# The expert stage with its seven possibly empty slots spread between blocks of eight sure slots, loops written out

### What is the reference?

```python
# layer 0: conditional grouped convolution, then a top-2 mixture of 8 experts over the 4096 tokens
h      = conv1d(x, weight, groups=4) + ctx + bias
logits = h @ W_gate + b_gate
top_idx = top_k(logits, 2)
y_all  = relu(einsum("bsd,edh->bseh", h, W_e) + b_e)
x      = x + mean of the two chosen y_all of each token
# layer 1: per-sample mixed 1x1 convolution, then a linear layer with int4 weights
x      = x + (mix(x) @ dequant(qweight) + bias)
```

### What was edited?

The slots keep their count of 71, but a function gives the tile that a slot works on: eight sure tiles, then one of the seven that may be empty, and so on, with the last eight sure tiles at the end. The tiles 64 to 70 so stand at slots 8, 17, 26, 35, 44, 53 and 62. All four engines of stage 2 take this order; each tile's result goes to the same rows of `result_d` as before. The loops of stage 2 become straight code on all engines, as the tile of a slot must be known when the program is built. The side work stays at the same slots.

```diff
+def unrolled(step, first, last):
+    for i in range(first, last):
+        step(i, i % U)
+
+def slot_order():
+    spare = list(range(SURE, NT))
+    every = SURE // (len(spare) + 1)
+    order = []
+    for t in range(SURE):
+        order.append(t)
+        if (t + 1) % every == 0 and spare:
+            order.append(spare.pop(0))
+    return order + spare
...
-        lo2, hi2 = 2 * U, NT // U * U - 2 * U
+        side_first = NT // U * U - 2 * U
+        tile_of = slot_order()
...
-                    sp.reg_load(row_reg, tab[0:1, bass.ds(a, 1)])
+                    sp.reg_load(row_reg, tab[0:1, tile_of[a]:tile_of[a] + 1])
...
-            stepped(sp, list_step, -3, lo2, hi2 - U, NT - 3)
+            unrolled(list_step, -3, NT - 3)
...
-                    act.dma_start(result_d[bass.ds(a * P, P), :], ring_b[:, j, :]).then_inc(result_out[j], 16)
+                    act.dma_start(result_d[tile_of[a] * P:(tile_of[a] + 1) * P, :], ring_b[:, j, :]).then_inc(result_out[j], 16)
...
-            stepped(act, step2, 1, lo2, hi2, NT)
+            unrolled(step2, 1, NT)
...
-                    expert = dve.value_load(tab[1:2, bass.ds(s, 1)], min_val=0, max_val=E - 1)
+                    expert = dve.value_load(tab[1:2, tile_of[s]:tile_of[s] + 1], min_val=0, max_val=E - 1)
...
-            stepped(dve, step2, -1, lo2, hi2, NT)
+            unrolled(step2, -1, NT)
...
-                expert = pe.value_load(tab[1:2, bass.ds(s, 1)], min_val=0, max_val=E - 1)
+                expert = pe.value_load(tab[1:2, tile_of[s]:tile_of[s] + 1], min_val=0, max_val=E - 1)
...
-                if isinstance(s, int) and s >= SURE:
+                if tile_of[s] >= SURE:
-                    in_use = pe.value_load(tab[2:3, s:s + 1], min_val=0, max_val=1)
+                    in_use = pe.value_load(tab[2:3, tile_of[s]:tile_of[s] + 1], min_val=0, max_val=1)
...
-            stepped(pe, step2, 0, lo2, hi2, NT)
+            unrolled(step2, 0, NT)
```

More of the change, by code:

```diff
@@ L837, in _ @@
             side_work = {1: rank_masks, 2: odd_even, 3: pick_halves, 4: lambda: nibbles(0), 5: lambda: nibbles(2),
-                         7: rank_sums, hi2: rank_rows, hi2 + 1: rank_split, hi2 + 2: lambda: find_places(0, 3),
-                         hi2 + 3: lambda: find_places(3, 6), hi2 + 4: lambda: find_places(6, E)}
-            stepped(dve, step2, -1, lo2, hi2, NT)
+                         7: rank_sums, side_first: rank_rows, side_first + 1: rank_split, side_first + 2: lambda: find_places(0, 3),
+                         side_first + 3: lambda: find_places(3, 6), side_first + 4: lambda: find_places(6, E)}
+            unrolled(step2, -1, NT)
             assert deqs[0] == N_DEQ
```

### What did one profiled run look like?

The page is one execution under the profiler, slowest core; times in us unless marked ns, Lnnn a source line. Parts: engine busy times, 40 slices in busy tenths (PEclk is TensorE's granted clock), DMA queues, the critical chain, the costliest instruction groups (busy, mean ns, idle before and its releaser), DMA issues. The chain is left out here.

```text
span 595.6 us, 11364 instructions
## 1 busy us (share of the span) xinstructions
PE 567.3 (95%) x2678; PEld 404.6 (68%) x2679; DVE 334.9 (56%) x970; ACT 132.2 (22%) x277; POOL 187.2 (31%) x191
## 2 busy tenths in 40 slices
PE   6899999999969999999999999997899999999994
PEld 6899999999954444444444444443688888888883
DVE  3477777777646634334334334475266666666662
ACT  2122222233201111211111111113122222222220
POOL 8044434443450000000000000000666666666622
PEclk9999999999979999999999999998999999999998
DMA  4997776666248554445454444447666666666611
GB/s 122 395 328 273 264 268 224 223 245 219 110 143 227 164 160 155 143 158 157 144 160 154 143 161 155 142 137 239 189 219 213 204 217 196 220 202 227 196 67 53
DMA packets 84188, 113.41 MB, mean 190 GB/s; under 512 B 14954, under 2 KB 51610, under 8 KB 82882
## 3 DMA queue, kind: packets, MB, share of 16 engines
q1 hardware_dynamic: 57936, 56.49, 30.2%
q0 software_dynamic: 10528, 33.75, 16.6%
q10 hardware_dynamic: 15698, 22.87, 10.8%
HBM read 66.64 MB, written 46.43 MB: 190 GB/s over the span
## 5 line engine op out<-in xcount | busy, mean ns | idle before, releaser
L1001 PE MATMUL bank<-we,hT 128*128 x536 | 230.9, 593 | 2.0 <-DVE hT L824 2.0
L1001 PEld LDWEIGHTS bank<-we,hT 128*128 128x128 f32 x536 | 101.5, 190 | 130.3 <-issue 130.2
L458 POOL DMA_INDIRECT we<-result_d,gidx x64 | 67.9, 1060 | 260.8 <-issue 259.3
L833 DVE TENSOR_TENSOR ring_a<-bank,be_bc 128x512 f32<-128x512 f32 x71 | 48.9, 690 | 125.9 <-PE bank L1001 117.0
L969 PE MATMUL bank<-wconv,phases 128*128 128x128 f32 x768 | 92.0, 277 | 0.7 <-ACT phases L490 0.7
L439 POOL DMA_INDIRECT lists_d<-htok,row_i x64 | 62.9, 982 | 94.1 <-issue 75.9
L540 ACT ACTIVATE ring_b<-ring_a 128x512 f32<-128x512 f32 x71 | 44.8, 630 | 207.0 <-DVE ring_a L833 206.6
L969 PEld LDWEIGHTS bank<-wconv,phases 128*128 128x128 f32 x768 | 89.2, 193 | 0.9 <-ACT phases L490 0.9
L1041 PE MATMUL bank<-mix_bd,we 128*128 (+1 forms) x256 | 68.4, 411 | 2.6 <-DVE we L877 2.6
L1041 PEld LDWEIGHTS bank<-mix_bd,we 128*128 128x128 f32 x256 | 62.2, 327 | 10.6 <-issue 7.4
L471 POOL TENSOR_TENSOR orow<-we 128x512 f32<-128x512 f32 x32 | 40.6, 1269 | 46.2 <-DVE we L863 46.2
(11 more groups left out here) (167 smaller groups left out, 500.2 us busy)
## 6 DMA issues: line engine op xcount, KB each, us to landing
htok<-lists_d SPq DMA_DIRECT2D x284, 64.0 KB, 2.4
result_d<-ring_b ACTq DMA_DIRECT2D x71, 256.0 KB, 2.5
xt<-in_x SPq DMA_DIRECT2D x64, 256.0 KB
we<-in_L_ffn_W_e SPq DMA_DIRECT2D x8, 1024.0 KB
out<-orow SPq DMA_DIRECT2D x32, 256.0 KB
lists_d<-orow SPq DMA_DIRECT2D x8, 256.0 KB
be_bc<-in_L_ffn_b_e ACTq DMA_DIRECT2D x1, 2048.0 KB
ctx_bc<-ctx_d SPq DMA_DIRECT2D x1, 1920.0 KB, 10.1
```

Of the source, the lines that this page charges most:

```text
L458: pool.indirect_dma_start(found[:, j, k, :], None, result_d, bass.IndirectOffsetOnAxis(ap=gidx[:, j, k:k + 1], axis=0), bounds_check=NT * ...
L833: dve.tensor_tensor(ring_a[:, j % 2, :], ps_exp[j % 2][:, :], be_bc[:, bass.ds(expert, 1), :].rearrange("p a n -> p (a n)"), ALU.add).then ...
L1001: mm = pe.matmul(ps_exp[j % 2][:, :], hT[:, j % 2, p * P:(p + 1) * P], we[:, bass.ds(expert, 1), p, :].rearrange("m a n -> m (a n)"), star ...
```

### What were the times without the change?

| what | value |
|---|---|
| measured time, median of 3 runs | 598.11 us (597.61 to 599.64) |
| profiled execution, span from first to last instruction | 595.6 us |
| mean granted TensorE clock over the span | 0.984 |
| busy: TensorE / VectorE / ScalarE / GpSimd | 567.3 / 334.9 / 132.2 / 187.2 us |
| expert products on TensorE (line 1001) | first start 177.5 us, last start 408.6 us |

### What was expected?

The prediction took TensorE to bound the expert stage. Stalls of 5.25 and 3.3 us less a tail 4.67 us shorter made the kernel 3.9 us longer, forecast at 601.8 us, range 599.2 to 605.0.

### Faster or slower?

The kernel now needs 0.58% more time.

The changed kernel takes 601.29 us (median of 10 runs, 600.23 to 603.33) against 597.75 us for the kernel before, run on the same chip (10 runs): a ratio of 1.0058, 95% interval 1.004 to 1.0075, so it is slower by 2.4 to 4.5 us. The profiled execution has a span of 599.5 us (595.6 before).

What follows compares the result with a forecast made beforehand.

Steps and rivals of the forecast that it cites:

- the order moves no work: Expert stage: 536 matmul records and bias additions for all 71 slots stay the same; only where the empty slots stand changes.
- The tail: Behind the last product: with a sure tile last, the wait of the gather for all stores shrinks by 4.67 us.
- An empty slot: Inside the expert stage, an empty slot stalls TensorE for 1.75 us; three of them (35, 44, 53) cost 5.25 us.
- refilling the pipeline: TensorE behind an empty slot: refilling the matmul pipeline costs about 0.15 us, as much as a hop.
- The fourth empty slot: Slot 62, behind slot 61's bias addition delayed by side work: 1.6 us more than the others, so 3.3 us.
- Straight code: Expert stage: straight code gives TensorE nothing, since it was already busy without gaps.
- The sum: Whole kernel: 5.25 plus 3.3 minus 4.67, so 3.9 us longer, on the path.
- the stage's added time: Expert stage: stalls of 5.25 us at three empty slots plus 3.3 us at the fourth, 8.55 us.
- The strongest way to the other side: TensorE's stall hidden by transposes running ahead: an empty slot costs under 0.5 us, time about 595 us; chance of faster 0.08.

### Why was the prediction right?

The main cause, shown: four of the 71 slots are empty, and moved inside the stage each of them stalls TensorE until VectorE has added the bias of the slot before and then transposed the tile of the slot behind. That makes gaps of 1.60, 1.60, 1.60 and 2.77 us and one of 0.23 in a stretch of products that had none. The expert stage up to the bias addition of its last used slot is 8.94 us longer, the tail up to the first gather 5.32 us shorter, and the kernel goes from 597.75 to 601.29 us. With the tiles back in their old order and the loops still written out it took 598.17 us and TensorE had no gap. With a third transposed buffer, a third result bank and an earlier table reading the same order of slots had gaps of 0.40 us and took 594.08 us.

- That the order moves no work and only shifts where the four empty slots stand held: 536 matmul records and 71 bias additions on both sides.
- The tail was put at 4.67 us shorter. The profile shows 5.32, of which 0.6 is a last store that landed in 2.00 instead of 2.62 us; with the old order in straight code it landed in 2.02 us too, so this is not the order's doing, and 4.7 is left for it.
- An empty slot was put at 1.75 us of stall, from 0.60 us of bias addition, 0.70 us of transpose, two hops of 0.15 us between the engines and as much again for refilling the pipeline. It measured 1.87 us: a gap of 1.60 and a restart of 0.27 us. The gap is what addition, transpose and hops give; the restart was the term that was sized too small.
- The fourth empty slot was put at 3.3 us because the bias addition before it comes late, by 1.6 us, behind VectorE's side work. The cause held, the size in part by luck. In the changed kernel this addition starts 1.31 us after the end of its product (388.56 against 387.25), of which 0.15 is the usual hop that the 1.75 us already hold, so the gap is 2.77 us, 1.17 more than the others, and 3.04 with the restart. A second gap of 0.23 us one product later, not foreseen, makes up for most of the rest: the 8.94 us of the stage less three times 1.87 leave 3.3 us for this slot. With this empty slot moved ahead of the side work the gap was 1.60 us and the kernel took 599.76 us.
- Straight code was said to give TensorE nothing, and it gave nothing: a ratio of 1.0014 (0.9999 to 1.003) with the straight code alone.
- The sum was 3.9 us. The spans differ by 3.9 us, the medians by 3.5. That the spans meet the sum so closely is luck: the stage's added time was forecast at 8.55 us and measured 8.94, the first product started 0.42 us later, which was not in the sum, and the tail's 5.32 in place of 4.67 makes up for nearly all of both.
- The strongest way to the other side was that transposes run ahead and hide the stall. They could not with two buffers: all four gaps were ended by the transpose. With three buffers and two banks the first three gaps fell only to 1.09 or 1.10 us, as the bias addition still stood in the way, and the time did not fall (601.36 us); in the profile, stage 3 lost the gain again at a lower granted clock, 0.66 against 0.83 from 430 to 440 us. A third bank brought 597.63 us, no faster than before the change.

What was missing from the prediction is TensorE's own path behind an empty slot. It was left out, which did no harm here, because it is shorter than VectorE's path: reading the table early changed no gap while there were two buffers (1.60 and 2.77 us stayed). It showed once VectorE was out of the way: 1.05 us, and 0.40 with the reading early.

### What carries over to other kernels?

As far as this kernel shows, work that may be skipped is cheap at the end of a stage only if nothing waits for that end, and cheap in the middle only if every ring (a set of buffers used in turn) that the skipping engine passes through lets its neighbours run a slot ahead, and the engine's own way past the skipped work is short; count both, here 4.7 us against about 9. With rings of two, skipping a slot lays the neighbour's two operations bare, here the bias addition and the next transpose, one behind the other, however short they are beside the work that usually hides them. When one path of a stall is taken away, look for the next one under it: here the transpose (1.60 us), then the bias addition (1.09), then the table reading (1.05), then the end of the product before and the semaphore steps (0.40).

### What did the runs show of the hardware that was not expected?

Reading one table value into TensorE's sequencer took 0.65 us of the path: the gap behind an empty slot was 1.05 us with the reading behind the branch and 0.40 us with it ahead. With three transposed buffers and three banks the trace shows the reading at the first empty slot as three instructions (L1001 is the line of the reading, PEldq the sequencer of TensorE's weight loads; durations in ns, starts in us):

```profile
L1001 PEldq TENSOR_LOAD <-tab x1: 303/303/303, 299.3 to 299.3; - x1
L1001 PEldq FUSED_REGOPS  x1: 151/151/151, 299.7 to 299.7; - x1
L1001 PEldq SEQ_ASSERT  x1: 18/18/18, 299.9 to 299.9; - x1
```

The load itself is 0.30 us of the 0.65; a register operation of 0.15, an assertion of 0.02 and the time between them are the rest. The Trainium skill, DMA: Bandwidth & Descriptors, section "Latency and other measured facts", states a floor of about 600 ns for a `tensor_load`. The records of the load do not agree: 0.30 us here, and 0.296 at the shortest of the 67 in that run.

The 0.40 us that remain hold no branch. With the reading early, the branch over the first empty product is done 6 us ahead of the gap (298.53 to 298.93 us), while earlier products still run:

```profile
L1018 PEldq COMPARE_BRANCH  x1: 212/212/212, 292.3 to 292.3; - x1
```

In the gap stand only the semaphore step that waits for that product and counts the empty slot as done (from 298.57 us), a second semaphore wait (298.72) and one register operation (298.83).

Restarting a run of float32 products after a gap cost 0.27 us beyond the gap itself, in every piece of 64 records (27.73 us against eight times 3.433), whether the gap was 0.40 or 1.60 us long. The records show two parts. Within a piece they start 0.43 us apart and stand with 0.59 us each, so each overlaps the next by 0.16 us, and a gap, counted from the end of the last record, has lost that overlap; these ends are modelled, so this part hangs on how the gap is counted. The other 0.10 us is the first record behind the gap, 0.69 us in place of 0.59.
